# Row scores of two heads in two 64-row tiles of the array, next to the attention products

**Profile.** How to read it: one execution, slowest core, us unless ns; L and a number is a source line. 1 busy time by engine, 2 the same in 40 slices (tenths; PEclk the granted TensorE clock), 3 DMA queues, 4 the chain that set the end, 5 groups by cost and what they waited for, 6 DMA issues and landing times.

```text
span 713.5 us, 13034 instructions
## 1 busy us (share of the span) xinstructions
PE 670.9 (94%) x4218; PEld 289.4 (41%) x4218; DVE 525.2 (74%) x1444; ACT 457.4 (64%) x977; POOL 307.4 (43%) x675
## 2 busy tenths in 40 slices
PE   6889999899999999999999999999999999999995
PEld 3434454444543422434434334343443433433344
DVE  5666787868689888868777876886877787688025
ACT  2156757566566677685786677668578666666742
POOL 6444357063170360283273355428327344242444
PEclk9999999999999999999999999999999999999998
DMA  2772542925618218316413721621551352132010
GB/s 75 197 218 66 179 97 69 263 69 159 160 53 236 77 58 251 107 34 184 132 36 91 223 63 41 205 79 35 183 167 35 93 165 67 35 82 58 2 56 16
DMA packets 81788, 78.76 MB, mean 110 GB/s; under 512 B 6580, under 2 KB 78388, under 8 KB 81720
## 3 DMA queue, kind: packets, MB, share of 16 engines
q1 hardware_dynamic: 81618, 77.90, 38.3%
q10 hardware_dynamic: 102, 0.02, 0.0%
HBM read 44.81 MB, written 32.52 MB: 108 GB/s over the span
## 4 chain that ended last, share of the span: by engine, by line
PE 74%; DVE 8%; ACT 6%; DMA 4%; issue 3%; POOL 3%; SPq 2%; POOLq 0%; DVEq 0%; ACTq 0%
PE pv_ps L1046 21%; PE st_ps L1020 17%; PE shared L1002 17%; PE shared L1085 6%; PE shared L1096 4%; ACT probs L836 3%; DVE neg_max L1288 3%; PE shared L1089 3%; DMA qstk<-off_rows 2%; PE shared L1079 1%; PE shared L1073 1%; DMA k_scratch<-k_parts 1%; PE st_ps L1023 1%; ACT att_u L847 1%; DMA x_in<-in_x 1%
## 5 line engine op out<-in xcount | busy, mean ns | idle before, releaser
L836 ACT ACTIVATE probs<-st_ps 128x512 f32<-128x512 f32 (+3 forms) x768 | 372.8, 544 | 151.0 <-PE st_ps L1020 103.6
L1288 DVE TENSOR_REDUCE neg_max<-shared 128x1 f32<-128x512 f32 x512 | 327.0, 683 | 74.3 <-PE shared L1002 70.6
L1020 PE MATMUL st_ps<-qstk,kstk 75*128 75x512 bf16 (+3 forms) x768 | 257.1, 354 | 15.7 <-ACT probs L836 13.0
L1002 PE MATMUL shared<-kstk,qstk 72*128 72x512 bf16 (+3 forms) x752 | 239.4, 356 | 4.4 <-DMA kstk<-k_scratch 1.9
L1046 PE MATMUL pv_ps<-probs,vpad 128*32 128x512 f32 (+3 forms) x1536 | 185.0, 554 | 0.7 <-ACT probs L836 0.7
L1285 DVE CUSTOM_DVE_ANT_0 masked<-shared,mask_q 128x128 bf16<-128x128 f32 (+3 forms) x256 | 113.3, 486 | 39.0 <-PE shared L1002 36.9
L1002 PEld LDWEIGHTS shared<-kstk,qstk 72*128 72x128 bf16 x752 | 71.4, 98 | 164.9 <-DVE neg_max L1288 73.5
L1020 PEld LDWEIGHTS st_ps<-qstk,kstk 75*128 75x128 bf16 x768 | 74.4, 98 | 90.8 <-ACT probs L836 38.0
L668 POOL CAST max_cols<-neg_max 128x16 bf16<-128x16 f32 x48 | 9.4, 196 | 116.2 <-DVE neg_max L1288 74.9
L679 POOL TENSOR_SCALAR var_e<-mv 128x4 f32<-128x4 f32 x22 | 5.0, 227 | 120.6 <-DVE mv L1230 120.2
L1046 PEld LDWEIGHTS pv_ps<-probs,vpad 128*32 128x32 f32 x1536 | 30.2, 108 | 63.8 <-ACT probs L836 35.2
(11 more groups left out here) (183 smaller groups left out, 668.4 us busy)
## 6 DMA issues: line engine op xcount, KB each, us to landing
qstk<-q_scratch SPq DMA_DIRECT2D x48, 288.0 KB
kstk<-k_scratch SPq DMA_DIRECT2D x48, 288.0 KB
q_scratch<-q_parts SPq DMA_DIRECT2D x33, 384.0 KB, 3.4
k_scratch<-k_parts SPq DMA_DIRECT2D x33, 384.0 KB, 4.4
w_post<-in_w_exp SPq DMA_DIRECT2D x8, 579.5 KB, 5.1
rows_post<-in_rows_exp SPq DMA_DIRECT2D x8, 384.0 KB, 3.6
w_in<-in_w_exp SPq DMA_DIRECT2D x8, 193.0 KB, 4.4
q_scratch<-q_parts SPq DMA_DIRECT2D x6, 192.0 KB, 4.3
```

Source lines behind the costliest of these rows:

```text
L836: nc.scalar.activation(probs[:, tick % PBUF, slot, lo:S], st_ps[:, (NJ * tick + slot) % RING, lo:S], ACT.Exp, scale=SCALE).then_inc(exp_do ...
L1002: nc.tensor.matmul(dst[:, 0:keys], qstk[0:KROWS, h, t * P:(t + 1) * P], kstk[0:KROWS, h, 0:keys], start=True, stop=True).then_inc(s_full, 1)
L1020: ins = nc.tensor.matmul(st_ps[:, i % RING, lo:S], kstk[0:KALL, h, key * P:(key + 1) * P], qstk[0:KALL, h, lo:S], start=True, stop=(b.step ...
L1288: ins = v.tensor_reduce(found, scores, AX.X, ALU.max, negate=True)
```

**Starting point.**

- median of 3 runs: 717.34 us (715.08 to 720.63)
- profiled execution, its own time: 715.32 us
- span of its profile: 713.5 us
- PE busy: 670.9 us, 94%
- DVE busy: 525.2 us, 74%
- ACT busy: 457.4 us, 64%
- POOL busy: 307.4 us, 43%
- mean granted TensorE clock: 0.995
- DMA moved: 78.76 MB

**Task.**

```python
scores = jnp.einsum('bhqd,bhkd->bhqk', q, k) / scale      # heads of 8 dimensions
scores = jnp.where(causal, scores, -jnp.inf)              # attention units only
probs = softmax(scores)
att = jnp.einsum('bhqk,bhkd->bhqd', probs, v)
...
x = layernorm(x + o)
ff = relu(x @ l1w.T + l1b) @ l2w.T + l2b                  # expert units only
```

**Patch.** The row scores drop one of the nine pairs of parts, the last with the last, which leaves 64 contracted rows (`KTILE`). The even head of a pair takes array rows 0 to 63, the odd head rows 64 to 127, each with a bank of its own. The odd heads' operands lie in new buffers on partitions 64 to 127, two groups deep, and are loaded from the same scratch once more. The T scores still use 72 rows and the offset rows, and the rows of the dropped pair now come from a scratch of their own. The order in a tick becomes T0; T1, T2, S0 with S1, P, S2 with S3; nothing in the third slot; T3. The first group of the first unit keeps whole-array products.

```diff
 NJ = 4
 PARTS = 3
 KROWS = PARTS * PARTS * HD
+PAIRS = PARTS * PARTS - 1
+KTILE = PAIRS * HD
 KALL = KROWS + PARTS
 VW = 16
 TICKS = NQ * T
...
-TENSOR_ORDER = (("T0",), ("T1", "S0", "S1", "T2", "P"), ("S2",), ("T3", "S3"))
+TENSOR_ORDER = (("T0",), ("T1", "T2", "S0", "P", "S2"), (), ("T3",))
...
             if b.score(tick)[0]:
                 for op in TENSOR_ORDER[slot]:
                     if op[0] == "S":
-                        self.users.append(("S", (b.u + 1) * NJ * TICKS + NJ * (tick - 8) + int(op[1])))
+                        n = (b.u + 1) * NJ * TICKS + NJ * (tick - 8) + int(op[1])
+                        self.users += [("S", n), ("S", n + 1)]
 
         def item(b, name):
             nonlocal last
...
         kstk = sb("kstk", [P, NQ * NJ, S], BF16)
         qstk = sb("qstk", [P, NQ * NJ, S], BF16)
+        kodd = sb("kodd", [P, 2, NJ // 2, S], BF16)
+        qodd = sb("qodd", [P, 2, NJ // 2, S], BF16)
...
-        scratch = [2, P, PARTS, PARTS, S]
-        q_dram = nc.dram_tensor("q_scratch", scratch, BF16).ap()
-        k_dram = nc.dram_tensor("k_scratch", scratch, BF16).ap()
+        q_dram = nc.dram_tensor("q_scratch", [2, P, PAIRS, S], BF16).ap()
+        k_dram = nc.dram_tensor("k_scratch", [2, P, PAIRS, S], BF16).ap()
+        q_least = nc.dram_tensor("q_least", [2, P, S], BF16).ap()
+        k_least = nc.dram_tensor("k_least", [2, P, S], BF16).ap()
...
-        q_rows = q_dram.rearrange("w (gp j sub d) a i n -> w gp sub (d a i) j n", gp=2, j=NJ, sub=2)
-        k_rows = k_dram.rearrange("w (gp j sub d) a i n -> w gp sub (d a i) j n", gp=2, j=NJ, sub=2)
+        def rows_of(dram):
+
+            return dram.rearrange("w (gp j sub d) c n -> w gp sub (d c) j n", gp=2, j=NJ, sub=2)
+
+        def odd_of(dram):
+
+            return dram.rearrange("w (gp jp jo sub d) c n -> w gp sub jo (d c) jp n", gp=2, jp=NJ // 2, jo=2, sub=2)
+
+        def least_of(dram):
+
+            return dram.rearrange("w (gp j sub d) n -> w gp sub d j n", gp=2, j=NJ, sub=2)
...
-        LOADS = {"qa": 2, "a_out": 3, "const": 5, "scr": 2 * PARTS}
+        LOADS = {"qa": 2, "a_out": 3, "const": 5, "scr": 2 * (PARTS + 1)}
+
+        def stk_after(v, g):
+
+            return ((v + 1) * 4 - (2 if g == 0 else 0)) * DMA
+
+        def least_after(v):
+
+            return (v + 1) * 2 * DMA
...
             def load_stack(v, g):
 
                 wait(sp, st_full, (v - 1) * NJ * TICKS + NJ * T * (g + 1))
-                wait(sp, s_full, (v - 1) * NJ * TICKS + NJ * T * (g + 1))
+                wait(sp, s_full, v * NJ * TICKS + NJ * T * (g - 1))
                 if v == 0 and g == 1:
                     sp.wait_ge(first_out, LOADS["scr"] * DMA)
                 if g == (2 if v == 0 else 0):
                     sp.wait_ge(scr_out, (v + 1) * LOADS["scr"] * DMA)
-                for dst, src in ((qstk, q_rows), (kstk, k_rows)):
-                    sp.dma_start(dst[0:KROWS, NJ * g:NJ * g + NJ, :], src[v % 2, g // 2, g % 2]).then_inc(stk_in[g], DMA)
-
-            def store_parts(b, name, dram, parts):
+                heads, at = slice(NJ * g, NJ * g + NJ), (v % 2, g // 2, g % 2)
+                sp.dma_start(qstk[0:KTILE, heads, :], rows_of(q_dram)[at]).then_inc(stk_in[g], DMA)
+                sp.dma_start(kstk[0:KTILE, heads, :], rows_of(k_dram)[at]).then_inc(stk_in[g], DMA)
+                if v > 0 or g > 0:
+                    sp.dma_start(qodd[KTILE:P, g % 2, :, :], odd_of(q_dram)[(*at, 1)]).then_inc(stk_in[g], DMA)
+                    sp.dma_start(kodd[KTILE:P, g % 2, :, :], odd_of(k_dram)[(*at, 1)]).then_inc(stk_in[g], DMA)
+                sp.dma_start(qstk[KTILE:KROWS, heads, :], least_of(q_least)[at]).then_inc(least_in[g], DMA)
+                sp.dma_start(kstk[KTILE:KROWS, heads, :], least_of(k_least)[at]).then_inc(least_in[g], DMA)
...
+            def store_part(name, w, rows, i, parts, done):
+
+                n = rows.stop - rows.start
+                last = PARTS - 1
+                if name == "q":
+                    dst, least = q_dram[w, rows, i:PAIRS:PARTS, :], q_least[w, rows, :]
+                else:
+                    dst, least = k_dram[w, rows, i * PARTS:min(i * PARTS + PARTS, PAIRS), :], k_least[w, rows, :]
+                copies = PARTS if i < last else PARTS - 1
+                sp.dma_start(dst, parts[rows, i, :].unsqueeze(1).to_broadcast([n, copies, S])).then_inc(done, DMA)
+                if i == last:
+                    sp.dma_start(least, parts[rows, i, :]).then_inc(done, DMA)
+
...
                 else:
                     evicted(pe, *held)
 
-            def score_tile(b, tick, c):
+            def score_pair(b, tick, c):
 
                 knd, v, g = b.score(tick)
                 if not knd:
                     return
                 t = tick % T
                 n = (b.u + 1) * NJ * TICKS + NJ * (tick - 8) + c
+                keys = (t + 1) * P if knd == "A" else S
+                cols = slice(t * P, (t + 1) * P)
+                even, odd = shared[:, use.bank(("S", n)), 0:keys], shared[:, use.bank(("S", n + 1)), 0:keys]
                 if v == 0 and g == 0:
                     if t == 0 and c == 0:
                         pe.wait_ge(first_made, 2)
-                    if t == 0:
-                        pe.wait_ge(heads_made, c + 1)
-                elif t == 0 and c == 0:
-                    pe.wait_ge(stk_in[g], (v + 1) * 2 * DMA)
+                    for p, dst in ((c, even), (c + 1, odd)):
+                        if t == 0:
+                            pe.wait_ge(heads_made, p + 1)
+                        wait_for_bank(("S", n + p - c))
+                        nc.tensor.matmul(dst, first_q[:, p, cols], first_k[:, 0:keys], start=True, stop=True).then_inc(s_full, 1)
+                    return
+                if t == 0 and c == 0:
+                    pe.wait_ge(stk_in[g], stk_after(v, g))
+                h = NJ * g + c
                 wait_for_bank(("S", n))
-                dst = shared[:, use.bank(("S", n)), :]
-                h = NJ * g + c
-                keys = (t + 1) * P if knd == "A" else S
-                if v == 0 and g == 0:
-                    nc.tensor.matmul(dst[:, 0:keys], first_q[:, c, t * P:(t + 1) * P], first_k[:, 0:keys],
-                                     start=True, stop=True).then_inc(s_full, 1)
-                    return
-                nc.tensor.matmul(dst[:, 0:keys], qstk[0:KROWS, h, t * P:(t + 1) * P], kstk[0:KROWS, h, 0:keys],
-                                 start=True, stop=True).then_inc(s_full, 1)
+                wait_for_bank(("S", n + 1))
+                nc.tensor.matmul(even, qstk[0:KTILE, h, cols], kstk[0:KTILE, h, 0:keys], start=True, stop=True,
+                                 tile_position=(0, 0)).then_inc(s_full, 1)
+                nc.tensor.matmul(odd, qodd[KTILE:P, g % 2, c // 2, cols], kodd[KTILE:P, g % 2, c // 2, 0:keys],
+                                 start=True, stop=True, tile_position=(KTILE, 0)).then_inc(s_full, 1)
 
             def key_scores(b, tick, j):
 
...
                     if b.u == 0 and g == 0:
                         pe.wait_ge(mod_made, 1)
                         pe.wait_ge(kones_made, 1)
-                        pe.wait_ge(stk_in[0], 2 * DMA)
+                        pe.wait_ge(stk_in[0], stk_after(0, 0))
                     if key == 0 and j == 0:
+                        pe.wait_ge(least_in[g], least_after(b.u))
                         pe.wait_ge(off_in[g], (b.u + 1) * DMA)
                     i = NJ * tick + j
 
...
```

More of the change, by code:

```diff
@@ L396, in adaln_kernel @@
         stk_in = [sem(f"stk{g}_in") for g in range(NQ)]
+        least_in = [sem(f"least{g}_in") for g in range(NQ)]
         vpad_ready = sem("vpad_ready")
@@ L505, in load_stack, with store_parts @@
                     sp.wait_ge(scr_out, (v + 1) * LOADS["scr"] * DMA)
-                for dst, src in ((qstk, q_rows), (kstk, k_rows)):
-                    sp.dma_start(dst[0:KROWS, NJ * g:NJ * g + NJ, :], src[v % 2, g // 2, g % 2]).then_inc(stk_in[g], DMA)
-            def store_parts(b, name, dram, parts):
+                heads, at = slice(NJ * g, NJ * g + NJ), (v % 2, g // 2, g % 2)
[17 more added lines that the diff above has]
+                    sp.dma_start(least, parts[rows, i, :]).then_inc(done, DMA)
+            def store_parts(b, name, parts):
                 v = b.u + 2
                 for g in range(NQ):
-                    wait(sp, stk_in[g], (v - 1) * 2 * DMA)
+                    if v > 1:
+                        sp.wait_ge(stk_in[g], stk_after(v - 2, g))
+                        sp.wait_ge(least_in[g], least_after(v - 2))
                 for i in range(PARTS):
@@ L518, in store_parts @@
                         sp.wait_ge((part_ready if i == 1 else split)[name], v + 1)
-                    dst = dram[v % 2, :, :, i, :] if name == "q" else dram[v % 2, :, i, :, :]
-                    sp.dma_start(dst, parts[:, i, :].unsqueeze(1).to_broadcast([P, PARTS, S])).then_inc(scr_out, DMA)
```

(13 more changed lines are left out.)

**Predicted.** The prediction took TensorE to bound the stages where the change acts. It summed 717 + 9 (expert units) + 8 (attention units) + 1 (loads) = 735 us, took 7 us off for 728 us, range 700 to 748 us.

**Effect.** The edit cost 5.0% of the run time.

The changed kernel takes 754.46 us (752.54 to 755.01, 4 runs) against 718.4 us for the kernel before on the same chip. The ratio is 1.0501, with a 95% interval of 1.0454 to 1.0549. The forecast was 728 us, in a range of 700 to 748.

The account below looks back on a forecast made before the run.

Parts of the forecast that it names:

- Two tiles run together: In each tick's row scores: two 64-row tiles running together remove two of four slots, saving about 0.43 us a tick.
- A change of the tiling costs 0.1 to 0.15 us: Around row scores: about 0.1 us on entry, 0.15 on leaving; two changes become four, so about 0.25 us comes back.
- T2 waits for the exponential of T3: In expert units: TensorE stands about 0.5 us in about 8 of 16 ticks; net 1.1 us lost per unit, 9 in eight.
- 7 us off its sum: On the 735 us sum: 7 us taken off because products counted as outside the gap may lie in it.
- TensorE bounds the stages where the change acts: Where the change acts: TensorE sets the time, busy 94% of the span and 74% of the chain.
- larger loads before the first unit: Before the first unit: the larger loads cost about 1 us.
- The attention units: In the four attention units: scores are shorter, tiling changes eat the saving, the wait stays; 6 to 10 us lost.
- The strongest way to the other side: In all ticks: added tiling changes nearly free, filled ticks gain 0.43 us, empty lose 0.07; about 694 us; faster chance 0.33.

**Why the forecast was too low.**

In what follows, T0 to T3 are the score tiles of a tick that ScalarE turns into exponentials, S0 to S3 its row scores, of which VectorE takes the maxima; an empty tick is one without projections, norms or feed-forward products, and a steady expert unit is one of those in the middle of the kernel.

**Main cause.** The new order on TensorE left VectorE's order as it was. TensorE makes the second score pair (S2 with S3) ahead of the products that stand in the tick's second slot, while VectorE evicted those products first and took the maxima of the pair after them. The next pair needs two banks at once and stood for them, 1.11 us in the worst tick. With VectorE's order alone brought into line, TensorE's untouched, the kernel took 737.7 instead of 754.5 us. With T2 moved back behind the first pair as well it took 729.4 us. So the two repairs of the order take back about 25 of the 36 us. The new order alone, without tiles and without the new loads, took 776.6 us against 718.8. The other 11 us are not settled as well. With the new scratch and loads but the old products and the old order the kernel took 727.0 us against 715.5, which is about as much; but with the loads alone the attention units took 186.6 us, and with both repairs 198.4. At a like granted clock (0.982 to 0.983) each of these two kernels was only 5 to 6 us slower than the kernel before.

**Two tiles run together, right.** The forecast took half of the four score slots, 0.43 us a tick, as saved. The halves of a pair start within 0.01 us of each other and the next product follows after 0.32 us. The Trainium skill, "TensorEngine Tiling (Array Packing)", Key Properties, says that different tiles can run matmuls in parallel; the trace agrees. Had they not, a tick would have been longer by another 0.43 us.

**A change of the tiling costs 0.1 to 0.15 us, about right.** T tile to pair and pair to T tile take 0.32 us where two T tiles take 0.22, so the two added changes cost 0.10 us each, 0.20 in all against 0.25 forecast. The same section of the Trainium skill says that changing the tiling mode drains TensorE; the gaps fit that, but no run here shows a drain as such. In the same order, the tiles took an empty tick from 3.27 to 3.04 us and an expert unit from 64.21 to 62.27 us. That is 0.12 us a tick over the unit, since part of the ticks was bound elsewhere.

**T2 waits for the exponential of T3, right, and slightly oversized.** T2 now comes right behind T3, T0 and T1, and needs the bank that the exponential of T3 frees. The forecast gave 1.16 us from T3 to T2, so a stand of 0.5 us and an empty tick longer by 0.32 us, in about 8 of the 16 ticks of a unit. It was 1.08 us, and 3.04 against 2.84 us, and the T tiles waited in 9 ticks. With VectorE's order alone brought into line, so that the pairs no longer stood for banks, the expert unit was 0.94 us longer than before; the forecast from this term and the tiles was 1.1. The forecast then took 7 us off its sum, since fewer ticks might stand; that was not earned, for the eight expert units without the bank wait were still 7.3 us longer, where the term said 9. Moving T2 back then took it to 58.93 us, 0.47 below the 59.40 of the kernel before. Alone, the same move gained 0.3 us a unit, because the bank wait took up what the other gave.

**The step that failed: VectorE is in no term of the sum.** The forecast began with "TensorE bounds the stages where the change acts" and counted TensorE and ScalarE only. VectorE was busy 74% of the span before, and TensorE waited under 2 us for its row maxima. But the change moved TensorE's S2 and S3 across the other products of their slot, and VectorE kept its old order: it stood idle 1.12 us for the projection while S2 and S3 lay ready, and TensorE then stood 1.11 us for their banks. Bringing VectorE's order into line was worth 1.93 us in each steady expert unit, about 15 us in eight, and 16.8 us in all. Without this wait the kernel took 737.7 us, inside the forecast range.

**The term that was mis-sized: "larger loads before the first unit: about 1 us".** Alone they cost about 11 us, of which about half goes with a lower clock. Three loads for each tensor and group stand where there was one, all issued from one queue; the first scores that read loaded copies stood 5.9 us for a load instead of 1.9 (3.4 in the changed kernel), and the attention units took 3.7 us more. Whether the stands brought the clock down isn't shown. The steady expert units didn't feel them.

**The attention units, undersized.** The forecast had 6 to 10 us lost in the four of them. They took 14.2 us more in the profiled execution; 3.7 us came with the loads alone, and their granted clock was 0.968 against 0.993, which is worth up to 5 us. How these shares overlap isn't separated.

With 15 us for VectorE and another 10 us for the loads put in, the forecast of 728 us comes to 753. That this is so near 754.5 is in part luck: the 7 us taken off and the undersized attention units work against each other.

**The strongest way to the other side** was that changes of the tiling cost nearly nothing: 694 us. They did cost 0.10 us each. That the bank wait would have hidden much of the gain in any case is argued, not shown.

**Open.** In the attention units the kernel with both repairs took 198.4 us, not less than the 197.1 of the changed kernel, against 186.6 with the loads alone. Their granted clock was 0.93 in it, 0.97 in the changed kernel and 0.98 with the loads alone; at full clock that is worth at most 13.9, 5.9 and 3.7 us, so clock could hide what the repairs and the tiles gain there. Why it fell wasn't tried.

In the same kernel T tiles stood 5.1 us in two places for something that the profile doesn't name, the longer stand in the fourth attention unit. The one in the third, at its fifth tick:

```profile
PE st_ps L1067 <- issue: 5.1, 2, 2.7
...
146.69 0.78 SPq L475 DMA_DIRECT2D qstk<-off_rows  x1
...
151.50 0.38 PE L1067 MATMUL st_ps<-qstk,kstk 75*128 75x512 bf16 x1 [2.38 <-issue]
```

In the kernel before, T tiles stood 2.1 us in these two units, and there the profile names the load of the offset rows:

```profile
PE st_ps L1020 <- DMA qstk<-off_rows: 2.1, 2, 1.4
```

The kernel makes the first T tile of a group wait for that load. Here its 48 packets of 256 bytes ended only at 150.30, 3.6 us after it was issued, among larger loads; in most groups they end about 1.7 us after it. So the stand was most likely for this load, which came late.

**What to carry to other kernels.**

When products are moved within one engine's order, lay the orders of all engines that free their banks beside it: a consumer that works through its own list in order, and still has an eviction first in it, turns the move into a wait, even with a quarter of its time idle. A tiled pair, issued behind the waits for both its banks, stands for the later of the two. And two waits on the same path hide each other: repaired one at a time they gained 17 and 4 us, together 25, so a repair that gains little alone isn't yet refuted.

**What the runs showed of the hardware.**

- Two 64-row tiles with 512 columns each take the time of one: next product after 0.32 us, of which 0.10 is the change of the tiling, against two scores at 0.22 us each in the whole array.
- Five changes of the tiling in a tick still gave an empty tick of 2.72 us, shorter than the 2.84 us with two changes and whole-array scores.
- 12 MB more of DMA traffic (78.76 to 91.11 MB, with the loads alone) left a steady expert unit at 59.39 us; it cost only where a product waited for a load.
- The kernel before took 713.8 us in a run with a mean granted clock of 0.996 and 721.2 and 721.9 us in runs with 0.983.
- In the changed kernel the granted clock was 1.00 from 229 to 239 us, where TensorE was busy 8.08 of 10 us, and 0.62 in the 9 us after it. Before the change TensorE was busy for all 10 us of that stretch and the clock stayed at 1.00.

The last point rests on these rows of the changed kernel and then of the kernel before:

```profile
229.00:239.00 10.00, 8.08 (x63) 2.83 (x63) 9.59 (x30) 5.25 (x16) 0.71 (x4) 1.00 0.88 252
```

```profile
229.00:239.00 10.00, 10.00 (x64) 4.79 (x67) 8.34 (x17) 6.77 (x14) 2.56 (x6) 1.00 0.67 172
```
